# 64-head attention: scores of the next round put in front of the transposes of this round's weights

### What is the reference?

```python
def proj(x, W, bias):
    y = x @ W.T + bias
    y = y.reshape(b, s, H, dk, M)          # H = 16, dk = 8, M = 4
    return jnp.transpose(y, (0, 2, 1, 3, 4))
qh, kh, vh = (interfere(qh), interfere(kh), interfere(vh))
scores = jnp.einsum('bhqdm,bhkdm->bhqkm', qh, kh) / math.sqrt(dk)
weights = jax.nn.softmax(scores, axis=3)
out = jnp.einsum('bhqkm,bhkdm->bhqdm', weights, vh)
out = jnp.transpose(out, (0, 2, 1, 3, 4)).reshape(b, s, dm)
return out @ Wo.T + bo
```

### Which lines change?

The first scores are issued once, ahead of all rounds. In each round the scores of the *next* round (of the next tile, after round 3) are issued just before the transposes of this round's weights, where before they came right behind those transposes. Both sit behind the same wait, for the subtraction of this round (`x3_sub`). Nothing is added or removed; two neighbouring groups of matmuls swap places in TensorE's order.

```diff
                     for r in range(ROUNDS):
                         rr = ROUNDS * t + r
-                        scores(rr, r, t, par)
 
                         def between(r=r, rr=rr):
...
                             between()
                         if r == 0 and not last:
                             pe.wait_ge(sem("x3_xTl"), t + 2)
+                        if r + 1 < ROUNDS:
+                            scores(rr + 1, r + 1, t, par)
+                        elif not last:
+                            scores(rr + 1, 0, t + 1, nxt)
                         weights_tr(rr)
+                scores(0, 0, 0, 0)
                 schedule(body)
                 weighted(ROUNDS * TILES - 1, ROUNDS - 1, TILES - 1, 1)
```

### Where does the old version spend its time?

One profiled execution on the slowest core, in us unless ns is written; L12 is line 12 of the kernel. 1 busy time (PEld: TensorE's weight loads), 2 busy tenths in 40 slices (PEclk: granted clock), 3 DMA queues, 4 the chain that ended last, 5 costly groups with the idle time before them and its releaser, 6 DMA issues. The chain is left out here.

```text
span 1288.2 us, 27095 instructions
## 1 busy us (share of the span) xinstructions
PE 1143.4 (89%) x10440; PEld 699.6 (54%) x10440; DVE 818.5 (64%) x1444; ACT 515.0 (40%) x1118; POOL 444.7 (35%) x945
## 2 busy tenths in 40 slices
PE   8498897897987789589999999999859999999997
PEld 2144455675545545266666666666524555555554
DVE  3787673765656665558888888888844353443534
ACT  3864355993567735602322333443433111111110
POOL 0379475324441347544443444445321000000000
PEclk9799998998999989789999999999979999999999
DMA  9500001353004300170000000000100000000000
GB/s 350 165 0 1 1 1 31 109 175 108 1 1 132 98 1 1 43 311 19 11 10 19 11 10 19 11 10 2 35 10 1 1 33 1 1 33 0 33 1 34
DMA packets 31714, 58.94 MB, mean 46 GB/s; under 512 B 4433, under 2 KB 7633, under 8 KB 31505
## 3 DMA queue, kind: packets, MB, share of 16 engines
q1 hardware_dynamic: 31600, 57.35, 13.4%
HBM read 53.14 MB, written 4.19 MB: 45 GB/s over the span
## 5 line engine op out<-in xcount | busy, mean ns | idle before, releaser
L136 POOL TENSOR_TENSOR held<-ln_const 1x1 f32<-1x1 f32 x304 | 61.2, 201 | 318.4 <-ACT scratch L151 302.5
L1082 PE MATMUL ps<-wide,xnT 128*128 128x512 f16 (+3 forms) x1152 | 165.5, 302 | 2.6 <-DVE xnT L599 2.6
L1481 ACT ACTIVATE pT<-ps 128x1024 f32<-128x1024 f32 x64 | 65.6, 1025 | 210.1 <-PE ps L1571 210.1
L1757 DVE SCALAR_TENSOR_TENSOR wx<-ps,usc,wx 128x512 f32<-128x512 f32 x56 | 42.1, 751 | 167.9 <-ACT wx L1812 167.8
L1812 ACT ACTIVATE wx<-ps,gsc 128x512 f32<-128x512 f32 x56 | 38.6, 689 | 251.0 <-PE ps L1840 251.0
L1839 PE MATMUL ps<-xT,wx 128*128 128x512 f16 x336 | 129.1, 384 | 1.4 <-DVE xT L1724 1.4
L1840 PE MATMUL ps<-xT,wx 128*128 128x512 f16 x336 | 128.6, 383 | 0.0
L1082 PEld LDWEIGHTS ps<-wide,xnT 128*128 128x128 f16 x1152 | 90.6, 100 | 69.2 <-issue 3.2
L1854 PE MATMUL ps<-down_r,hid_r 128*128 128x512 f32 x448 | 123.0, 416 | 4.2 <-DVE hid_r L1763 4.2
L1412 DVE TENSOR_REDUCE mx<-ps 128x16 f32<-128x1024 f32 x64 | 78.3, 1223 | 36.3 <-PE ps L1563 35.8
L1854 PEld LDWEIGHTS ps<-down_r,hid_r 128*128 128x128 f32 x448 | 83.7, 188 | 28.6 <-DVE hid_r L1763 5.2
(11 more groups left out here) (259 smaller groups left out, 2232.4 us busy)
## 6 DMA issues: line engine op xcount, KB each, us to landing
eT<-in_ctxT SPq DMA_DIRECT2D x48, 256.0 KB, 2.7
erow<-in_ctx SPq DMA_DIRECT2D x32, 256.0 KB, 2.7
x<-in_x SPq DMA_DIRECT2D x2, 2048.0 KB, 16.3
out<-x SPq DMA_DIRECT2D x16, 256.0 KB, 2.0
wide<-in_gate_t SPq DMA_DIRECT2D x1, 3584.0 KB, 11.9
wide<-in_up_t SPq DMA_DIRECT2D x1, 3584.0 KB, 21.0
wx<-in_ctx SPq DMA_DIRECT2D x3, 1024.0 KB, 10.4
wide<-in_w SPq DMA_DIRECT2D x1, 3072.0 KB, 13.3
```

The lines of the kernel that those rows point to most:

```text
L1082: last = nc.tensor.matmul(dst, xs[:, part, k, :], w[ph][:, k, cols], start=k == 0 and part == 0 and w is w_hi, stop=closed and k == KD - 1 ...
```

### What were the times without the change?

| what | value |
|---|---|
| median of 3 runs | 1289.7 us |
| the profiled execution: its own time, its span | 1289.99 us, 1288.2 us |
| TensorE busy in the whole span | 1143.4 us (89%) |
| VectorE busy in the whole span | 818.5 us (64%) |
| ScalarE, GpSimd busy in the whole span | 515.0 us, 444.7 us |
| VectorE idle before the maximum (L1412, 64 rounds), released by the scores (L1563) | 36.3 us |
| TensorE idle before the transposes (L1571, 64 rounds) | 6.5 us |

### Did it help?

The edit cost 0.53% of the run time.

The kernel became slower: 1296.17 us (median of 5 runs, 1294.41 to 1300.78) against 1289.7 us (5 runs, 1287.51 to 1292.22), a ratio of 1.0053 with a 95% interval of 1.0029 to 1.0078. The profiled execution took 1294.61 us, its span is 1292.7 us, 4.5 us more than before.

What follows compares the result with a forecast made beforehand. TensorE was taken to bound the attention. With 0 for tiles 0 to 14 and about 1 us saved in the last tile, 1289.7 - 1.0 = 1288.7 us, stated as 1288.6 us, between 1282 and 1294.5.

Steps and rivals of the forecast that it cites:

- TensorE bounds the attention: Attention, tiles 0 to 14: TensorE is busy for 345.86 of 361 us, so at most 15.1 us can be won.
- earlier scores buy nothing while a projection covers VectorE: First 15 tiles: VectorE gets scores about 1.0 us earlier per round, but TensorE never waits long for the subtraction; gain 0.
- The exponential keeps enough slack: Middle tiles: exponential ends at 739.12, weighting could start at 739.39; about 0.27 us left for the handover, no stall expected.
- The feared way to slower: 45 rounds with a next-tile projection: TensorE stalls some 0.15 us each, +6.8 us, about 1296 us; slower by over 0.2%: 0.18.
- In the last tile a round falls from 4.35 to about 4.0 us: Last tile, where nothing covers the waits: 0.35 us saved in each of three rounds, about 1 us in all.
- The four terms of the estimate: Last tile's round afterwards: scores 0.7, transposes 1.0, exponential with handovers 1.1, weighting 1.1, estimated at about 4.0 us.
- TensorE's small waits: First 15 tiles: waits for V rows, previous tile's residual and low half of x hang on unmoved work; 0 change.

### Why was the prediction wrong?

The main cause: the change delays the exponential by the time of the scores, about 0.6 us. Behind the exponential ScalarE prepares the context input of a later tile (`context_high`), GpSimd finishes that input, and then GpSimd converts a piece of the FFN weights. Delayed in this way, the conversion now falls wholly on VectorE's normalisation and stretches it from 1.98 us to 2.73 or 3.97 us in the seven tiles that have one. VectorE's residual, which follows the normalisation, comes later, TensorE waits for it (1.25 or 2.5 us in place of 0.65 in the tiles read), and the periods of these seven tiles, from each to the next, grow from 171.2 to 178.5 us in all. With the conversion moved to another time, the new order took 1281.34 us; with only `context_high` put ahead of the exponential, 1284.56 us; and the old order with that step delayed by a 0.83 us copy took 1295.28 us, about as much as the changed kernel's 1296.17 us.

Point by point:

- *TensorE bounds the attention, and earlier scores buy nothing while a projection covers VectorE.* Right: without a conversion a tile takes 23.73 us after and 23.76 us before, although VectorE's wait for scores fell from 36.3 to 2.6 us in all.
- *The exponential keeps enough slack, so TensorE does not stall for it in the middle tiles.* Right: in a middle tile it ends at 740.39, and the weighting starts at 740.56 when the projection lets it, 0.17 us later, where 0.27 us had been estimated. The feared way to slower, a stall for the exponential in 45 rounds, did not happen. The time named for it (about 1296 us) was met by luck, by another way.
- *In the last tile a round falls from 4.35 to about 4.0 us, 1 us in all.* Right in kind, too small: rounds there took 3.84 and 3.93 us, and 1.55 us was won up to the last projection. The four terms of the estimate (0.7, 1.0, 1.1 and 1.1 us) add up to 3.9 us and not 4.0, which is closer to the measured rounds.
- *TensorE's small waits hang on its own projections or on the weighting, which keep their places; 0 for the first 15 tiles.* This step failed. The wait for the residual hangs on the normalisation just ahead of it on VectorE, which the prediction did not look at. Its 1.98 us in the converting tiles was mostly a wait for GpSimd's conversion: with the conversion moved away it took 0.55 to 0.57 us in 12 of 14 tiles. In the new order the conversion's start hangs on the exponential, which the change makes later. The cost was 7.3 us in place of 0.

The Trainium skill, "SBUF — State Buffer", section "SBUF: two separate sides", says that GpSimd shares a pair of SBUF ports with VectorE instructions that run in a two-port mode or have two SBUF inputs (these only against a GpSimd instruction that reads SBUF), that the pair is an exclusive lock, and that the loser blocks fully. The traces agree that the normalisation is blocked. In the traces of the six kernels (before, after and the four experiments) 78 of the 84 normalisations of tiles 2 to 15 came while GpSimd was running, and each of them ended 0.27 to 0.30 us after the end of a GpSimd instruction. The other six took 0.54 us. No trace shows the port itself. The same section gives the pair to whichever instruction starts first. Here that does not settle the order: the normalisation's row begins 0.24 us ahead of the conversion's, but an earlier GpSimd instruction was still running then, and the conversion went first.

The profiled spans differ by 4.5 us, not by 7.3 - 1.55 = 5.7 us. The attention began 0.7 us later, and the last projection was 1.4 us shorter: 5.09 us before and 3.67 us after. In the kernel before, the granted clock averaged 0.94 from 921 to 950 us, a stretch in which TensorE kept waiting, and one matmul of that projection took 1193 ns in place of 592, as at the lower level of 1.2 GHz. The old order with only `context_high` put earlier, which leaves the time as it was (1289.71 us), has 3.67 us too, so this is not put down to the order. The rest, about half a microsecond, lies in other parts of the program.

### What carries over to other kernels?

When a change moves an instruction later on an engine with time to spare, follow what stands behind it in that engine's queue, and then what waits for that, until the chain meets the busy engine again. A duration that varies between repetitions of the same instruction (0.54, 1.05, 1.98 us before the change) is a wait in disguise: look for the engine whose end it follows. And the time of an off-path instruction is worth choosing: moving one conversion out of the way turned a loss of 0.5% into a gain of 0.5%.

### What did the runs show of the hardware?

A VectorE instruction that waits for GpSimd is not always served when the running GpSimd instruction ends. In the changed kernel it was passed over by the conversion in all seven tiles, and in two of them by the bias addition as well (3.97 us instead of 2.73). In the old order with the 0.83 us copy, where it also came just ahead of the conversion, it was passed over in all seven tiles too (2.69 us). In tiles without a conversion it got in between two GpSimd instructions, here ahead of the bias (timeline after):

```profile
700.93 1.15 POOL L1308 TENSOR_TENSOR e<-eT,e 128x512 f16<-128x512 f32 x1
...
701.79 0.57 DVE L172 TENSOR_SCALAR wx<-x,mean_var,rstd 128x512 f32<-128x512 f32 x1
702.04 1.46 POOL L1317 TENSOR_TENSOR x<-x,wide 128x512 f32 x1
```

It came 0.29 us before the end of the GpSimd instruction then running, and was through 0.28 us after it. What decides which of the two goes next stays open.
